# Splitting the edge rows into bf16 parts in the first stage, in rows of 80 columns, and one bf16 product for a bias

## The chip, the cores and the metric

The kernel runs on one core of one Trainium2 chip. The metric is the device time of one execution in microseconds; it was timed three times. A profiled execution beside them gives the trace from which every row below is taken.

## The reference

The input is a graph of 3125 nodes and 100000 directed edges, sorted by destination, with 16 features for each node and 16 for each edge. Four layers follow each other; each takes relu(layernorm(x)) as `h` and adds its result to `x`: a mean-aggregating layer, a graph convolution with three rounds, a sheaf layer and an attention layer.

```python
x = x + L0(h, edge_index); x = x + L1(h, edge_index)
# L2 (sheaf), for each edge, v = relu([h_src, h_dst] @ W1.T + b1) @ W2.T + b2, both ways round;
#   F = I - 2 v v^T / |v|^2 for both; msg = deg-scaled F_s F_d^T h; summed at src and at dst
x = x + L2(h, edge_index)
# L3 (attention)
w_m = (efeat @ W_msg + b_msg).reshape(E, 16, 16)
w_a = (efeat @ W_attn + b_attn).reshape(E, 16, 16)
e1, e2 = w_m * h_src, w_a * h_src
attn = softmax of e2 over the edges of one destination
x = x + segment_sum(e1 * attn, dst).sum(axis=1)
```

`efeat` is the input `edge_attr_16`, of shape 100000 x 16 in float32. It is used in L3 alone and depends on nothing that the kernel computes.

## The kernel before, in words

The program is a row of stages. Each stage is a block of instruction streams, one for each engine it uses, and it ends in a barrier of all engines: a stage starts when the slowest engine of the one before has finished. Inside a stage the order on an engine is the written order, and engines wait for each other by semaphores.

- `stage_pad` (to about 9 us) copies the ids of the edges into padded tables.
- `stage_offsets` (9.3 to 113.2 us) finds for each node where its edges begin. SyncE (SP) loads the last id of each block of 128 edges (L209), TensorE spreads them to all partitions (L229), VectorE (DVE) counts in 25 steps how many lie below each node (L254) and makes block numbers (`block_at`, L256). GpSimd (POOL) then fetches 25 windows of ids with indirect DMAs (L238). VectorE casts them (L258), counts within them (L260) and writes `first` (L262). SP stores it (L216), and loads it back shifted by one (L220) so that VectorE has the degrees (L267). ScalarE (ACT) has no work in this stage. POOL also sets zeros (L234) that SP stores as empty lists (L214).
- `stage_order` (113.8 to 226.3 us) ranks the nodes by their degree; VectorE and ScalarE share the comparisons.
- `stage_adjacency` (226.8 to 609.3 us) builds the adjacency matrix `A` in SBUF. After its index preparation, VectorE makes one-hot operands in 104 groups (L598 and L600), TensorE multiplies them (L621) and ScalarE moves the products to `A` (L634). Beside it, in the same stage, POOL splits the edge features. Each float32 number becomes three bf16 numbers: the high part, the rest after it rounded (middle), and what is then left (low). 98 pieces of 1024 edges are loaded by SP (L502, two buffers), split by four POOL instructions (L550, L553, L555, L558) and stored by SP (L505) to the table `ea_parts` in DRAM. A row of that table has 128 bf16 columns: the high part three times, the middle part twice, the low part once, and 32 columns with three ones and zeros.
- `stage_more_windows`, `stage_layers01` (613.7 to about 979 us).
- `stage_sheaf` (980.9 to about 2340 us) goes through 112 chunks of 1024 edge slots. POOL fetches eight node rows in eight indirect DMAs for each chunk (L1312). TensorE makes the hidden layer and then `v`: the bias is a float32 product of one row, `ones` (1x128) by `b2` (1x256), which is two instructions on TensorE (L1351), followed by eight products with the weights (L1353).
- `stage_attention` (about 2340 to 4094 us) goes through the same 112 chunks. For each, POOL fetches eight `h` rows (L1661) and one piece of `ea_parts` (L1657). TensorE turns the eight 128x128 blocks of that piece by transposes (`turn`, L1685). ScalarE copies them to SBUF (L1753), and TensorE multiplies them with the weights (`weigh`, L1694) and sums messages (L1702). VectorE multiplies and reduces (L1856, L1830, L1872 to L1878, L1838).

## Time and profile before

| what | value |
|---|---|
| median of three runs | 4093.93 us (4089.07 to 4096.86) |
| the profiled execution | 4096.15 us, of which 4094.5 us are the span of the trace |
| TensorE, busy | 2771.4 us (68%) |
| VectorE, busy | 2726.9 us (67%) |
| ScalarE, busy | 990.8 us (24%) |
| GpSimd, busy | 2795.4 us (68%) |
| mean granted TensorE clock | 0.863 of full speed |

The busy shares over the whole span are averages over stages that have little in common. Since each stage ends in a barrier, the profile is read stage by stage: the views by stretches of time show which engine is busy in each, and the timeline shows which instruction ends last.

### The profile page before, as it was taken

Reading aid. Unit: us, or ns where it says so; the run is one execution under the profiler, and the core shown is the slowest. Engines: PE = TensorE matmul, PEld = TensorE weight load, DVE = VectorE, ACT = ScalarE, POOL = GpSimd, SP = SyncE. Lnnn points to the kernel's source line nnn. Section 1 sums busy time; section 2 is a strip of 40 time slices with the busy share of each in tenths; the row PEclk is TensorE's granted clock in tenths of the full one; section 3 lists DMA queues with packets and bytes.
Section 4 is the critical chain, followed back from the end, with each engine's and each line's share of the span. In section 5 each row is a group of like instructions: output and inputs, shape, how many; then the busy total and the mean of one; then the engine's idle time right before and its main releaser. Section 6 shows DMA issues by size and latency. Waiting matters only on the chain. (4 is left out here: it accounts for less than half of the span.)

```text
span 4094.5 us, 58911 instructions
## 1 busy us (share of the span) xinstructions
PE 2771.4 (68%) x15438; PEld 1532.6 (37%) x15496; DVE 2726.9 (67%) x4526; ACT 990.8 (24%) x1853; POOL 2795.4 (68%) x2826
## 2 busy tenths in 40 slices
PE   0026307884598889989998357777777777776773
PEld 0016306773355555555555123333333333332321
DVE  3449502331366665666666289999999999999994
ACT  0415203320122222222222012222222222222220
POOL 2169863443777777777777478888888887777762
PEclk9999998775689998999989678888888888888886
DMA  1011231002566666666666111111111111111110
GB/s 48 17 42 64 93 123 52 13 8 29 125 169 171 163 168 168 165 166 171 168 161 171 40 26 23 23 23 23 23 25 23 23 23 22 22 22 23 21 26 2
DMA packets 182644, 293.25 MB, mean 72 GB/s; under 512 B 85533, under 2 KB 117006, under 8 KB 182431
## 3 DMA queue, kind: packets, MB, share of 16 engines
q0 software_dynamic: 102368, 248.55, 25.1%
q1 hardware_dynamic: 80168, 43.98, 3.9%
q8 instruction: 35, 0.57, 0.1%
q14 instruction: 19, 0.15, 0.0%
q10 hardware_dynamic: 54, 0.00, 0.0%
HBM read 256.72 MB, written 36.44 MB: 72 GB/s over the span
## 5 line engine op out<-in xcount | busy, mean ns | idle before, releaser
L1661 POOL DMA_INDIRECT att_hs<-h_table,att_ids x896 | 1138.7, 1271 | 273.1 <-issue 266.4
L1312 POOL DMA_INDIRECT shf_rows<-sheaf_table,shf_ids x896 | 911.3, 1017 | 298.8 <-issue 287.6
L1702 PE MATMUL att_sum_ps<-att_e,all_const 128*128 x1808 | 973.9, 689 | 137.4 <-DVE att_sum_ps L1838 137.4
L1361 PE MATMUL shf_sum_ps<-shf_rows,shf_spread_msg 128*128 x1792 | 742.3, 551 | 2.8 <-DVE shf_spread_msg L1500 2.8
L1702 PEld LDWEIGHTS att_sum_ps<-att_e,all_const 128*128 128x128 f32 x1808 | 389.8, 222 | 637.5 <-issue 621.5
L1856 DVE TENSOR_TENSOR att_e<-att_w_ps,att_hs 128x1024 f32 x448 | 525.5, 1214 | 37.0 <-issue 37.0
L1768 ACT ACTIVATE att_e<-att_e x224 | 248.2, 1155 | 985.5 <-DVE att_e L1878 985.5
L1694 PE MATMUL att_w_ps<-att_w,att_ea_t 128*128 128x512 bf16 x839 | 258.5, 408 | 293.2 <-DVE att_e L1856 288.5
L1361 PEld LDWEIGHTS shf_sum_ps<-shf_rows,shf_spread_msg 128*128 128x128 f32 x1792 | 339.0, 205 | 225.5 <-issue 78.1
L1479 DVE TENSOR_TENSOR shf_prod<-shf_v_sb,shf_own 128x256 f32 x112 | 48.0, 428 | 375.7 <-ACT shf_squares L1448 375.7
L1878 DVE TENSOR_TENSOR att_e<-att_e x112 | 286.5, 2558 | 3.9
L997 PE MATMUL n_agg_ps<-n_parts,A 128*128 128x48 bf16 (+2 forms) x3125 | 145.8, 210 | 204.2 <-DVE n_parts L1097 203.4
L1830 DVE TENSOR_TENSOR att_e<-att_e x226 | 274.1, 1213 | 1.5 <-ACT att_e L1768 1.5
L1694 PEld LDWEIGHTS att_w_ps<-att_w,att_ea_t 128*128 128x128 bf16 x896 | 74.6, 99 | 446.9 <-DVE att_e L1856 347.9
L1353 PEld LDWEIGHTS shf_v_ps<-shf_W,shf_hidden 128*128 128x128 f32 x1792 | 211.7, 194 | 37.8 <-issue 37.8
L1353 PE MATMUL shf_v_ps<-shf_W,shf_hidden 128*128 128x32 f32 x1792 | 224.1, 280 | 0.0
L997 PEld LDWEIGHTS n_agg_ps<-n_parts,A 128*128 128x128 bf16 x3125 | 144.8, 100 | 205.2 <-issue 173.1
L1441 ACT ACTIVATE shf_hidden<-shf_hid_ps,shf_b 128x512 f32<-128x512 f32 x224 | 141.8, 684 | 226.3 <-PE shf_hid_ps L1343 226.3
L1657 POOL DMA_INDIRECT att_ea<-ea_parts,att_ids x112 | 133.9, 1195 | 66.5 <-issue 31.1
L1334 PE MATMUL shf_turn_ps<-all_const,shf_h_pair 128*128 128x128 f32 x224 | 57.0, 343 | 162.4 <-ACT shf_h_pair L1432 162.2
L621 PE MATMUL adj_ps<-adj_hot_hi,adj_ids 64*128 64x25 bf16 x3200 | 125.2, 221 | 57.8 <-DVE adj_hot_hi L600 57.8
L1445 ACT ACTIVATE shf_v_sb<-shf_v_ps x112 | 43.0, 384 | 476.5 <-PE shf_v_ps L1353 476.5
(337 smaller groups left out, 3737.0 us busy)
## 6 DMA issues: line engine op xcount, KB each, us to landing
ea_parts<-adj_ea_parts SPq DMA_DIRECT2D x98, 256.0 KB
shf_rows<-sheaf_table,shf_ids POOLq DMA_INDIRECT x896
att_hs<-h_table,att_ids POOLq DMA_INDIRECT x896, 2.4
adj_ea<-in_edge_attr SPq DMA_DIRECT2D x98, 64.0 KB, 1.9
sheaf_table<-n_hot SPq DMA_DIRECT2D x25, 204.0 KB, 1.9
chunk_lists<-off_no_lists SPq DMA_DIRECT2D x2, 972.0 KB
shf_flat<-chunk_lists POOLq DMA_DIRECT2D x2, 972.0 KB, 5.6
att_flat<-chunk_lists POOLq DMA_DIRECT2D x2, 972.0 KB, 5.2
```

Source lines behind the costliest of these rows:

```text
L997: mm = pe.matmul(agg_ps[b][:, 0:3 * w], g.A[:, shi, t * P:(t + 1) * P], parts_view(a)[:, shi, :], start=shi == 0, stop=shi == TILES - 1)
L1312: pool.indirect_dma_start(rows[:, q, e, :], None, g.table_d[:], bass.IndirectOffsetOnAxis(ids[:, q, e:e + 1], 0)).then_inc(gathered[q % 2] ...
L1353: mm = pe.matmul(v.rearrange("p (a t d) -> p a t d", a=2, t=CHUNK)[:, :, t, :], hidden[:, t % 4, t // 4, :], W2[:].rearrange("p (a d) -> p ...
L1361: mm = pe.matmul(sum_ps[:, 0:C_NODE - C_IOTA], spread_msg[:, b, t].rearrange("p l d -> p (l d)"), rows[:, bass.ds(k % SETS, 1), t, 2 * D + ...
L1441: act.activation(hidden[:, 2 * half:2 * half + 2].rearrange("p j h e -> p j (h e)"), hid_ps[:, 2 * half:2 * half + 2, 0:2 * P], ACT.Relu, ...
L1661: pool.indirect_dma_start(hs[:, q, e, :], None, g.h_d[:], bass.IndirectOffsetOnAxis(ids[:, q, e:e + 1], 0)).then_inc(gathered[q % 2], 16)
L1694: mm = pe.matmul(w_ps[:, pair % 2, r, :], ea_t[:, b, 2 * pair + r, :], w6[:], start=True, stop=True)
L1702: mm = pe.matmul(sum_ps[:], g.const[:, C_EYE:C_EYE + P], slots(k + 3, r, r + 1).rearrange("p r i a j -> p (r i a j)"), start=False, stop=F ...
L1768: act.activation(e2_rows(k, a, b), e2_rows(k, a, b), ACT.Exp).then_inc(exped, 1)
L1830: dve.tensor_tensor(e1(k + 3, a, b), e1(k + 3, a, b), e2(k + 3, a, b), ALU.mult).then_inc(num_ready, 1)
L1856: dve.tensor_tensor(slots(k, 2 * p, 2 * p + 2).rearrange("p r i a j -> p r i (a j)"), w_ps[:, p % 2].rearrange("p r (i c) -> p r i c", i=D ...
L1878: dve.tensor_tensor(all_slots, all_slots, top.broadcast_to([P, CHUNK + 1, D, D]), ALU.subtract).then_inc(subbed, 1)
```

## The change

There are three parts.

1. The split of the edge features leaves `stage_adjacency` (POOL's and SP's part of it is removed) and goes into `stage_offsets`. The 99968 edges that divide by 128 are laid out as 781 for each partition, and cut into 11 pieces of 71 (128x1136 float32, 582 KB); the last 32 edges are a tail of their own. SP loads all pieces after `lasts_i`. ScalarE writes the high part twice (`high`, 2272 elements in a partition), VectorE subtracts it (`rest`, 1136), ScalarE rounds that (`middle`, 1136), VectorE subtracts it (`low`, 1136), and ScalarE's DMA queue stores the piece (128x5680 bf16, 1.454 MB). The loads have a buffer each. The parts have a ring of 8, so `high` of the pieces 8, 9 and 10 waits until the stores of 0, 1 and 2 have landed. VectorE does its part between `block_at` and the wait for the windows of ids. POOL clears the 16 spare columns of the ring and sets three of them to one. The last wait for the stores stands at the end of ScalarE's part of `stage_order`.
2. A row of the table has 80 columns (`EA_WIDE`): high, high, middle, 16 columns with three ones, low. `turn` makes the same 128 rows of its output out of two overlapping windows of 64 columns for each of the eight rows, and one transpose of 128 columns comes first. The order of the weights' rows (`W_ROWS`) and the constants that choose parts follow the new order.
3. The bias of the sheaf layer is prepared by VectorE at the start of the stage as three bf16 rows, and its product is one bf16 instruction, 3x128 by 3x256.

```diff
@@ stage_offsets
+                for j in range(EA_PIECES):
+                    sp.dma_start(g.ea[:, j], edges_of(ins["edge_attr_16"], j)).then_inc(ea_in[j], 16)
+                sp.dma_start(g.ea_tail[:], ins["edge_attr_16"][P * EA_EACH:E, :]).then_inc(ea_in[EA_PIECES], 16)
...
+                pool.memset(g.tail_parts[:], 0.0).then_inc(ones_set, 1)
+                pool.memset(g.ea_parts[:, :, :, EA_ONES:EA_ONES + D], 0.0).then_inc(ones_set, 1)
...
+                pool.memset(g.ea_parts[:, :, :, EA_ONES:EA_ONES + 3], 1.0).then_inc(ones_set, 1)
...
+                act.wait_ge(ones_set, 4)
+                high(EA_PIECES)
+                for j in range(EA_RING):
+                    high(j)
+                for j in range(EA_PIECES):
+                    middle(j)
+                    if j:
+                        store(j - 1)
+                    if j and j - 1 + EA_RING < EA_PIECES:
+                        act.wait_ge(g.ea_out, 16 * j)
+                        high(j - 1 + EA_RING)
...
+                rest(0)
+                for j in range(EA_PIECES):
+                    rest(j + 1)
+                    low(j)
+                low(EA_PIECES)
                 dve.wait_ge(windows_in, 16 * TILES)
@@ stage_order
+                act.wait_ge(g.ea_out, 16 * (EA_PIECES + 1))
@@ stage_adjacency
-                with pool.Fori(0, EA_PAIRS) as i:
-                    for b in range(2):
-                        split_piece(i * 2 + b, i, b, False)
-                for piece in range(2 * EA_PAIRS, EA_PIECES):
-                    split_piece(piece, piece // 2, piece % 2, True)
@@ stage_sheaf
-                    pe.matmul(v, ones[:], b2[:].rearrange("o a t d -> o (a t d)"), start=True, stop=False, skip_group_check=True)
+                    pe.matmul(v, ones[BIAS_AT:BIAS_AT + 3], b2_bf[BIAS_AT:BIAS_AT + 3], start=True, stop=False,
+                              skip_group_check=True)
...
+                dve.wait_ge(loaded, 16 * SHEAF_LOADS)
+                three, const = slice(BIAS_AT, BIAS_AT + 3), g.const[BIAS_AT:BIAS_AT + 3]
+                for i in range(3):
+                    c.step(dve.tensor_copy(b2_parts[i][three], b2[three]))
+                    if i < 2:
+                        c.step(dve.tensor_tensor(b2[three], b2[three], b2_parts[i][three], ALU.subtract))
@@ stage_attention
+                    pe.transpose(t_ps[:, 0, :], ea[:, b].rearrange("p c k -> p (c k)")[:, 0:P], g.eye_bf[:])
                     for r in range(CHUNK):
-                        mm = pe.transpose(t_ps[:, r, :], ea[:, b, r, :], g.eye_bf[:])
+                        for half in range(2):
+                            mm = pe.transpose(t_ps[half * 4 * D:(half + 1) * 4 * D, r, :], ea[:, b, r, half * D:(half + 4) * D],
+                                              g.eye_bf[:])
```

VectorE in `stage_offsets` before, from the cast of the last ids to the windows of ids:

```order
9 L248 CAST off_lasts<-off_lasts_i 1x784 [waits off_lasts_in]
10 L251 COPY off_lasts_bc<-off_bc 128x392 [waits off_spread_done,off_dve_n]
11 L251 COPY off_lasts_bc<-off_bc 128x392
12 L254 TENSOR_SCALAR off_junk,off_below<-off_lasts_bc,all_const 128x784 [waits off_dve_n] x25
13 L256 CAST off_block_at<-off_below 128x25 [waits off_dve_n]
14 L258 CAST off_window<-off_window_i 128x3200 [waits off_windows_in,off_dve_n]
```

VectorE in the same place after the change (`early_ea` are the loaded pieces, `early_ea_parts` the ring):

```order
13 L320 CAST off_block_at<-off_below 128x25 [waits off_dve_n]
14 L325 TENSOR_TENSOR early_ea<-early_ea,early_ea_parts 128x1136 [waits off_ea_high,off_dve_n]
15 L325 TENSOR_TENSOR early_ea<-early_ea,early_ea_parts 128x1136 [waits off_ea_high]
16 L330 TENSOR_TENSOR early_ea_parts<-early_ea,early_ea_parts 128x71x16 [waits off_ea_mid]
...
34 L330 TENSOR_TENSOR early_ea_parts<-early_ea,early_ea_parts 128x71x16 [waits off_ea_mid]
35 L325 TENSOR_TENSOR early_ea_tail<-early_ea_tail,early_tail_parts 32x16 [waits off_ea_high]
36 L330 TENSOR_TENSOR early_ea_parts<-early_ea,early_ea_parts 128x71x16 [waits off_ea_mid]
37 L330 TENSOR_TENSOR early_tail_parts<-early_ea_tail,early_tail_parts 32x16 [waits off_ea_mid]
38 L338 CAST off_window<-off_window_i 128x3200 [waits off_windows_in]
```

Twenty-two large subtractions (and two of the tail) now stand on VectorE between `block_at` and the cast of the windows.

ScalarE in `stage_offsets`, where it had nothing before, has this after the change:

```order
14 L274 ACTIVATE early_ea_parts<-early_ea 128x71x32 [waits off_ea_in7]
15 L282 ACTIVATE early_ea_parts<-early_ea 128x71x16 [waits off_ea_rest] x2
16 L289 DMA ea_parts<-early_ea_parts 128x5680 [waits off_ea_low]
17 L274 ACTIVATE early_ea_parts<-early_ea 128x71x32 [waits off_ea_in8,early_ea_out]
18 L282 ACTIVATE early_ea_parts<-early_ea 128x71x16 [waits off_ea_rest]
19 L289 DMA ea_parts<-early_ea_parts 128x5680 [waits off_ea_low]
20 L274 ACTIVATE early_ea_parts<-early_ea 128x71x32 [waits off_ea_in9,early_ea_out]
```

The row 17 waits for the store of row 16 to land, and the `middle` of row 18, for which VectorE waits, stands behind it.

TensorE's `turn` in the attention loop, before:

```order
753 L1685 MATMUL att_t_ps<-all_eye_bf,att_ea 128x128 [waits att_ea_t_ready,att_masked]
754 L1685 MATMUL att_t_ps<-all_eye_bf,att_ea 128x128 x7
```

and the same place after the change:

```order
753 L1709 MATMUL att_t_ps<-all_eye_bf,att_ea 128x128 [waits att_ea_t_ready,att_masked]
754 L1712 MATMUL att_t_ps<-all_eye_bf,att_ea 64x128 x16
```

Eight transposes have become 17, sixteen of them half as high; what stands around them is the same.

## Rows read from the trace of the kernel before

**Rows 1.** Busy time in three stretches: PE, PEld, DVE, ACT, POOL; clock, DMA share, GB/s
```profile
281.00:463.80 182.80, 125.22 (x3200) 114.55 (x3200) 180.71 (x208) 90.31 (x200) 167.63 (x143) 1.00 0.19 64
463.80:609.50 145.70, 0.00 (x0) 0.00 (x0) 0.00 (x0) 0.00 (x0) 98.58 (x225) 1.00 0.37 128
2340.00:4094.00 1754.00, 1241.86 (x3545) 522.73 (x3602) 1574.89 (x1583) 394.66 (x564) 1311.90 (x1061) 0.83 0.12 22
```
**Rows 2.** Timeline, ends of both halves of stage_adjacency: start us, duration us, engine, line
```profile
463.20 0.51 ACT L634 ACTIVATE A<-adj_ps 128x400 f32 x1 [1.09 <-PE adj_ps L621]
...
609.79 0.12 POOL L690 MEMSET more_at_i<- 128x25 int32 x1 [2.52 <-POOLq L497]
```
**Rows 3.** Timeline of VectorE in the one-hot loop
```profile
421.71 1.52 DVE L598 TENSOR_TENSOR adj_ids<-adj_lo_t,adj_numbers 128x2048 bf16<-128x2048 bf16 x1
...
423.66 1.21 DVE L598 TENSOR_TENSOR adj_ids<-adj_lo_t,adj_numbers 128x2048 bf16<-128x2048 bf16 x1
...
425.27 1.21 DVE L598 TENSOR_TENSOR adj_ids<-adj_lo_t,adj_numbers 128x2048 bf16<-128x2048 bf16 x1
```
**Rows 4.** Timeline at the start of stage_adjacency
```profile
226.79 0.96 POOL L530 MEMSET adj_ea_parts<- 128x1024 bf16 x1 [14.10 <-POOLq L305]
...
227.04 1.63 DVE L572 COPY adj_at<-all_first 128x25 f32<-128x25 f32 x1 [0.74 <-PEq L305]
```
**Rows 5.** Timeline of stage_offsets
```profile
9.27 1.72 POOL L234 MEMSET off_no_lists<- 128x1944 int32 x1 [8.28 <-POOLq L146]
...
14.67 0.56 DVE L248 CAST off_lasts<-off_lasts_i 1x784 f32<-1x784 int32 x1 [5.14 <-DMA off_lasts_i<-dst_pad]
...
46.27 0.18 DVE L256 CAST off_block_at<-off_below 128x25 int32<-128x25 f32 x1
...
79.94 1.83 DVE L258 CAST off_window<-off_window_i 128x3200 f32<-128x3200 int32 x1 [33.49 <-DMA off_window_i<-dst_pad,off_block_at]
...
91.75 0.38 SPq L216 DMA_DIRECT2D first_pad<-all_first  x1
...
108.92 0.38 SPq L220 DMA_DIRECT2D all_deg<-first_pad  x1
...
113.04 0.19 DVE L267 TENSOR_TENSOR all_deg<-all_deg,all_first 128x25 f32<-128x25 f32 x1 [21.32 <-DMA all_deg<-first_pad]
```
**Rows 6.** Stretch with two 972 KB stores under way (columns of rows 1); a load's landing time
```profile
14.00:16.00 2.00, 0.72 (x1) 0.49 (x2) 0.56 (x1) 0.00 (x0) 0.00 (x0) 1.00 0.92 350
...
adj_ea<-in_edge_attr SPq DMA_DIRECT2D x98, 64.0 KB, 1.9
```
**Rows 7.** Timeline of VectorE: a float32 operation of 1024 elements with two inputs in SBUF
```profile
3000.55 1.22 DVE L1872 TENSOR_TENSOR att_best<-att_e 128x1024 f32 x1
```
**Rows 8.** Page's groups: busy us, mean ns, idle before; and the timeline of one sheaf chunk
```profile
L1312 POOL DMA_INDIRECT shf_rows<-sheaf_table,shf_ids x896 | 911.3, 1017 | 298.8 <-issue 287.6
...
1607.96 1.63 POOL L1312 DMA_INDIRECT shf_rows<-sheaf_table,shf_ids  x1 [0.30 <-issue]
...
1608.87 0.69 PE L1351 MATMUL shf_v_ps<-shf_b,shf_ones 1*128 1x256 f32 x2
```
**Rows 9.** Timeline of one chunk of the attention loop
```profile
3005.37 0.61 PE L1685 MATMUL att_t_ps<-all_eye_bf,att_ea 128*128 128x128 bf16 x8
...
3007.46 0.11 PEld L1694 LDWEIGHTS att_w_ps<-att_w,att_ea_t 128*128 128x128 bf16 x2 [1.66 <-DVE att_e L1856]
...
3008.57 1.01 ACT L1753 ACTIVATE att_ea_t<-att_t_ps 128x1024 bf16 x1
3008.59 0.61 PE L1694 MATMUL att_w_ps<-att_w,att_ea_t 128*128 128x512 bf16 x2 [0.52 <-DVE att_e L1856]
...
3010.19 2.35 DVE L1856 TENSOR_TENSOR att_e<-att_w_ps,att_hs 128x1024 f32 x2
```
**Rows 10.** All transposes of line L1685: nanoseconds min/median/max, first and last start
```profile
L1685 PE MATMUL att_t_ps<-all_eye_bf,att_ea x896: 219/219/314, 2364.6 to 4000.4; 128*128 128x128 bf16 x180
```
**Rows 11.** Busy time in a stretch of stage_layers01, columns as in rows 1
```profile
655.00:675.00 20.00, 15.94 (x69) 12.90 (x67) 5.36 (x12) 9.18 (x14) 8.31 (x11) 0.51 0.17 59
```

More of the change, by code:

```diff
@@ L179, in _, with stage_offsets @@
                 act.wait_ge(x_tail, 16)
-def stage_offsets(nc, g):
+def stage_offsets(nc, g, ins):
     with ExitStack() as ctx:
@@ L204, in stage_offsets, with split_of, edges_of @@
         spare_row = s.sb("spare_row", [1, D])
+        ea_in = [s.sem(f"ea_in{j}") for j in range(EA_PIECES + 1)]
+        ones_set, ea_high, ea_rest, ea_mid, ea_low = map(s.sem, ("ones_set", "ea_high", "ea_rest", "ea_mid", "ea_low"))
+        def split_of(j):
+            if j == EA_PIECES:
+                return g.ea_tail[:], g.tail_parts[0:EA_TAIL]
+            return g.ea[:, j], g.ea_parts[:, j % EA_RING]
+        def edges_of(rows, j):
+            whole = rows[0:P * EA_EACH, :].rearrange("(p c) d -> p c d", p=P)
+            return whole[:, j * EA_PIECE:(j + 1) * EA_PIECE, :]
         with nc.Block() as block:
@@ L256, in _, with rest, low @@
                 c.step(dve.tensor_copy(block_at[:], below[:]))
+                def rest(j):
+                    rows, parts = split_of(j)
+                    dve.wait_ge(ea_high, j + 2 if j < EA_PIECES else 1)
+                    dve.tensor_tensor(rows, rows, parts[..., 0:D], ALU.subtract).then_inc(ea_rest, 1)
+                def low(j):
+                    rows, parts = split_of(j)
+                    dve.wait_ge(ea_mid, j + 1)
+                    dve.tensor_tensor(parts[..., 4 * D:5 * D], rows, parts[..., 2 * D:3 * D], ALU.subtract).then_inc(ea_low, 1)
+                rest(0)
[3 more added lines that the diff above has]
+                low(EA_PIECES)
                 dve.wait_ge(windows_in, 16 * TILES)
@@ L469, in stage_adjacency @@
         numbers = s.sb("numbers", [P, P, NODES], BF16)
-        ea = [s.sb(f"ea{b}", [P, CHUNK, D]) for b in range(2)]
-        ea_rest = s.sb("ea_rest", [P, CHUNK, D])
-        ea_parts = [s.sb(f"ea_parts{b}", [P, CHUNK, P], BF16) for b in range(2)]
-        cleared, split = s.sem("cleared"), s.sem("split")
-        ea_in = [s.sem(f"ea_in{b}") for b in range(2)]
-        ea_out = [s.sem(f"ea_out{b}") for b in range(2)]
         ps = [[s.ps(f"ps{b}{h}", [P, NODES * TILES]) for h in range(2)] for b in range(2)]
@@ L1200, in stage_sheaf @@
         b1 = s.sb("b1", [P, 1])
-        b2 = s.sb("b2", [1, 2, CHUNK, D])
-        ones = s.sb("ones", [1, P])
+        b2 = s.sb("b2", [P, 2 * CHUNK * D])
+        b2_parts = [s.sb(f"b2_part{i}", [P, 2 * CHUNK * D], BF16) for i in range(3)]
+        b2_bf = s.sb("b2_bf", [P, 2 * CHUNK * D], BF16)
+        ones = s.sb("ones", [P, P], BF16)
         zeros = s.sb("zeros", [P, C_NODE - C_IOTA])
@@ L1928 @@
 EA_SETS = 4
+W_ROWS = (0, D, 2 * D, 4 * D, 5 * D, 7 * D)
 LOW = -1.0e30
@@ L1972, in build @@
         stage_pad(nc, g, ins)
-        stage_offsets(nc, g)
-        stage_order(nc, g)
+        with ExitStack() as early:
+            se = Scope(nc, early, "early")
+            g.ea = se.sb("ea", [P, EA_PIECES, EA_PIECE, D])
+            g.ea_parts = se.sb("ea_parts", [P, EA_RING, EA_PIECE, EA_WIDE], BF16)
+            g.ea_tail = se.sb("ea_tail", [EA_TAIL, D])
+            g.tail_parts = se.sb("tail_parts", [EA_TAIL + CHUNK, EA_WIDE], BF16)
+            g.ea_out = se.sem("ea_out")
+            stage_offsets(nc, g, ins)
+            stage_order(nc, g)
         with nc.sbuf_tensor("A", [P, TILES, NP], BF16) as A:
```

114 lines of the change are left out of this document (49 added, 65 removed).

## The prediction

> **What bounds the kernel now.** I read the busy time by stage first, because every stage ends in a barrier and the page's shares mix them. In stage_adjacency the reader sees two halves [rows 1]. Up to 463.8 us VectorE is busy 180.7 of 182.8 us, so it sets the pace of the one-hot loop. From 463.8 to 609.5 us TensorE, VectorE and ScalarE show no instruction at all, while GpSimd is busy 98.6 of 145.7 us: that is the split of the edge features, alone. The timeline gives the borders [rows 2]: the last ScalarE move ends at 463.71, and the next stage's first instruction starts at 609.79. Then I looked at how the halves touch each other [rows 3, 4], at stage_offsets, where the split goes [rows 5 to 7], and at one chunk of each of the two long loops [rows 8 to 10]. In stage_attention VectorE is busy 1574.9 of 1754.0 us [rows 1]; in stage_sheaf the gathers take 911.3 us and the pauses before them 298.8, together 1210 us for 112 chunks, 10.8 us each, which is the length of the loop [rows 8].
>
> **Part 1a, the split leaves stage_adjacency.** The stage then ends with the last move. From 463.71 to a next start takes about 0.6 us (in stage_offsets the last instruction ends at 113.23 [rows 5] and the next stage begins near 113.8). So 609.79 − 464.3 = 145.5 us go. Two smaller gains come before that. VectorE's L598 takes 1.21 us mostly, but one in three takes 1.52 and its group 1.95 instead of 1.61 us (421.71 to 423.66, then to 425.27) [rows 3]. The loop's mean is 180.7 / 104 = 1.737 us. Without GpSimd's split I take 1.61 for all: 104 × 0.127 = 13.2 us. At the stage's start a copy of 25 elements took 1.63 us beside a GpSimd memset [rows 4]; its like without one takes 0.18 (L256 in [rows 5], the same 25 elements), so 1.5 us go. What is late next is VectorE again, and nothing behind it: TensorE and ScalarE are busy 125 and 90 of 183 us [rows 1]. Sum of the stage: **−160 us**. Bounds: −145.5 if the loop gains nothing, −165 if the gathers at the start gain too.
>
> The Trainium skill ("SBUF — State Buffer", section "SBUF: two separate sides") says of the port pair that VectorE and GpSimd share that it is an exclusive lock for a whole instruction. The 1.63 us agree with it. By that rule the stretched L598 are all owed to GpSimd, and the sum stays.
>
> **Part 1b, the split enters stage_offsets.** VectorE gets 22 subtractions of 1136 elements. A float32 operation of 1024 with two SBUF inputs takes 1.22 us [rows 7], so 1.35 each, 29.7 us. They stand between L256 (done at 46.45) and the cast of the windows, L258, where VectorE was idle for 33.49 us [rows 5]. If nothing else held them they would be hidden. Three things do.
>
> First, GpSimd's memsets. L234 takes 1.72 us for 1944 elements, 0.885 ns each [rows 5]; the ring's columns are 8 × 71 × 16 = 9088 elements, 8.0 us, from about 11.1 to 19.1, and the ones 1704, 1.5 us. VectorE's cast of the last ids stood at 14.67 [rows 5], in the middle of that. As [rows 4] show a copy held for the length of a memset, I expect it near 19.5: about +5 us for all that follows. At the low end it isn't held (0), at the high end it waits for both (+6.5).
>
> Second, the ring. Let T be the time at which L256 is done, 46.45 + 5 = 51.5. A store of 1.454 MB runs at about 350 GB/s, the rate of the two 972 KB stores [rows 6], 4.2 us; a small transfer lands in 1.9 [rows 6], so it lands about 6 us after its issue. ScalarE's `high` of 2272 elements takes twice what 1024 take (1.01 us [rows 9]), 2.2, and `middle` 1.1. For each of three pieces ScalarE waits for a landing, does `high`, and only then the `middle` for which VectorE's `low` waits: 6.1 + 2.2 + 1.1 = 9.4 us instead of the 2.7 that VectorE needs for a piece. That is 3 × 6.7 = 20 us more, less the 1.4 of a `rest` that runs ahead: VectorE is through at T + 29.7 + 18.6 = T + 48.3 = 99.8. The windows of ids landed 33.5 us after L256 before; even if each of the 25 gathers were held by half a microsecond beside VectorE's subtractions (one took 1.63 us beside such an operation against 1.02 in the mean [rows 8]) they would be there at T + 46. So L258 moves from 79.94 to about 99.8, +19.9. Loads don't matter: 6.4 MB and the lists take some 25 us at 350 GB/s and are in before T. Bounds: 0 where the stores land so early that no wait is met, +30 where a landing takes 9 us.
>
> Third, the queues' backlog. Seven or eight stores follow the third wait at VectorE's pace of one in 2.7 us, faster than 4.2 us each: 8 × 4.2 = 34 us from T + 33 on end near T + 68, 119. SP's store of `first` (L216 to L220: 91.75 to 108.92, 17 us of tiny pieces [rows 5]) now starts at about 111.6, and shares the engines for the first 8 us; I take +5 (0 to +10). The rest of the stage, from L258 to 113.23, keeps its 33 us. Sum: 99.8 + 33.3 + 5 = 138 instead of 113.2, **+25 us** (bounds 0 and +45). The last wait for the stores, in stage_order, is met long before.
>
> **Part 2, rows of 80 columns.** GpSimd's gather of one piece in attention costs its issue and not its bytes, so nothing changes there. TensorE's `turn` becomes 17 transposes. The eight take 0.61 us [rows 9], 0.219 each and overlapped, and the slowest single one takes 0.314 [rows 10]. Afterwards TensorE waits 1.66 us for VectorE's L1856, and the second pair ends at 3009.20 while VectorE takes it up only at 3010.19 [rows 9]: about 1.5 + 1.0 = 2.5 us of slack. ScalarE's copy of the turned blocks starts at 3008.57, 2.6 us after the turn ended at 3005.98 [rows 9]. Bounds for 17: 17 × 0.056 = 0.95 us, if each goes at the spacing of those eight ((0.61 − 0.22) / 7), and 17 × 0.314 = 5.3 us, if none overlaps with another and the clock is low. I take 1.3, near the row, and VectorE sets the pace as before: **0** (bounds −5 and +246, see the rivals).
>
> The Trainium skill ("TensorE: Matmul & The Clock Gate", section "Weight-path perf modes — Fast Weight Load (FWL) and DoubleRow") says that the fast load of weights is used only for 128 weights that are not float32, and these halves have 64. No row here has a bf16 load of 64 columns. By the rule each half would cost more than half a whole one, which makes the rival below likelier, not the sum.
>
> **Part 3, the sheaf bias.** The two float32 instructions take 0.69 us in a chunk [rows 8]. One bf16 product should take 0.2 to 0.3, so TensorE gains some 0.45 us in each of 112 chunks. But the loop goes at GpSimd's pace, and TensorE's work lies beside it; only the last chunk and chunks at a low clock feel it. **−3 us** (bounds 0 and −50, which is 112 × 0.45). VectorE's eight preparatory steps of at most 0.43 us fall into a wait for the own rows at the stage's start.
>
> **Elsewhere.** TensorE now comes to stage_layers01 without a pause of 146 us. Its granted clock there goes down to 0.51, the lower level of 1.2 GHz, in one stretch of float32 products [rows 11]; whether a shorter rest beforehand shifts such stretches can't be told from here: 0, bounds −5 and +10.
>
> **Sum.** −160.2 + 25 − 3 + 0 = −138.2 us. Against the profiled execution (4096.15 us, its span and 1.65 around it) that is 3957.9; against the median of the runs, 4093.93, it is 3955.7. I say **3956 us**.
>
> **The rivals.**
> - *The split is hidden altogether.* The stores land in 3 to 4 us, the memset doesn't hold the cast, and 29.7 us fit in 33.5. For it: the gap of 33.49 us [rows 5]. Against: the three waits for landings need under 2 us each. Offsets +3 instead of +25: 3957.9 − 22 = 3936.
> - *The first stage costs far more.* Stores at half the rate (strips of 11 KB on 128 partitions beside loads, tiny writes of `first` queued behind 34 us of stores, GpSimd's gathers and VectorE in turn holding each other). Each store's 4.2 us more adds 13 in the ring and 10 to 15 in the backlog: +25 becomes +50, 3983.
> - *TensorE is late in attention (the other side).* The halves don't overlap at all and a `turn` takes 5.3 us: 5.3 − 0.6 − 2.5 = 2.2 us in each chunk, 112 × 2.2 = +246, so 4200. It would be slower than before from 138.2 / 112 = 1.23 us beyond the slack, a turn of 4.3 us or 255 ns for each transpose. For it: each takes 219 ns from start to end even at the full clock [rows 10]. Against: the whole ones overlap down to 56 ns, and the halves wait for nothing between them. A weaker form (a turn of 3.5 us, +0.4 in a chunk) gives +45, 4000.
> - *Nothing moves* would need the tail of 145.7 us to reappear in the first stage, for which no row speaks.
>
> **How the numbers follow.** My case has 0.60 (3942 to 3972 by the bounds of the ring and the backlog taken one at a time), hidden altogether 0.13, first stage far more 0.17, the weaker form of the late TensorE 0.06, the full one 0.04. The range from 3930 to 3990 holds the first three. About 0.2% (8 us) is what a measurement of this kernel can tell from no change. Faster by more: 0.95; within: 0.01; slower: 0.04.
>
> **What would show it.** The profile after should have no stretch with GpSimd alone before the next stage; L598's counterpart near 1.21 us without an exception and a group every 1.61; in stage_offsets ScalarE idle three times on the landing of a store, VectorE's cast of the windows near 100 us and the stage's end near 138; the wait before the loads' first cast near 19 us; in attention an unchanged 14 us for a chunk, with the wait of `weigh` for VectorE shorter by what the turn grew. I am wrong in kind if VectorE waits for `weigh`, and wrong in size if stage_offsets ends before 120 or after 155.

## The result, and the profile after

| what | before | after |
|---|---|---|
| median of the runs timed together | 4092.53 us | 3918.82 us (3906.27 to 3922.45, 4 runs) |
| the profiled execution | 4096.15 us, span 4094.5 | 3919.98 us, span 3918.3 |
| GpSimd busy | 2795.4 us | 2510.4 us |

The ratio is 0.9565 with a 95% interval of 0.9549 to 0.9580: the change saves 174 us, where 138 were forecast and the range ended at 3930. It is faster than the range allows.

Because each stage starts at a barrier, the start of its first instruction in the timeline gives a ledger. "Forecast" is the prediction's term.

| stage | before, us | after, us | difference | forecast |
|---|---|---|---|---|
| ahead of stage_offsets | 9.3 | 9.0 | −0.3 | 0 |
| stage_offsets | 104.5 | 115.8 | +11.3 | +25 |
| stage_order | 113.0 | 112.4 | −0.6 | 0 |
| stage_adjacency | 383.0 | 210.2 | −172.8 | −160 |
| stage_more_windows | 3.9 | 6.1 | +2.2 | 0 |
| stage_layers01 | 367.2 | 371.4 | +4.2 | 0 |
| stage_sheaf | 1358.6 | 1338.5 | −20.1 | −3 |
| stage_attention | 1755.0 | 1755.0 | 0.0 | 0 |
| sum | | | −176.1 | −138.2 |

So three terms were off, all the same way: 13.7 us in stage_offsets, 12.8 in stage_adjacency and 17.1 in stage_sheaf. First stage_adjacency, in the timeline of the changed kernel (start, duration, engine, line):

```profile
288.37 0.22 DVE L606 COPY adj_hi_t<-adj_ps_t 128x128 bf16<-128x128 bf16 x1
289.28 1.23 DVE L612 TENSOR_TENSOR adj_ids<-adj_lo_t,adj_numbers 128x2048 bf16<-128x2048 bf16 x1 [0.70 <-DVE adj_hi_t L606]
290.43 0.36 DVE L614 TENSOR_TENSOR adj_hot_hi<-adj_hi_t,adj_numbers 128x400 bf16<-128x400 bf16 x1
290.70 1.22 DVE L612 TENSOR_TENSOR adj_ids<-adj_lo_t,adj_numbers 128x2048 bf16<-128x2048 bf16 x1
...
444.83 0.36 DVE L614 TENSOR_TENSOR adj_hot_hi<-adj_hi_t,adj_numbers 128x400 bf16<-128x400 bf16 x1
...
446.57 0.51 ACT L648 ACTIVATE A<-adj_ps 128x400 f32 x1 [0.90 <-PE adj_ps L635]
447.35 0.12 POOL L698 MEMSET more_at_i<- 128x25 int32 x1 [176.94 <-ACTq L693]
```

The tail in which GpSimd was alone is gone: the last move to `A` (the L634 of [rows 2]) and the next stage are 0.3 us apart. The loop goes from 289.28 to 445.19, 155.9 us for 104 groups, 1.50 us each. The prediction had 1.61, and the kernel before 1.74. The second operation of a group (L614 here, L600 in the kernel before) isn't in [rows 3]; in the timeline of the kernel before it reads:

```profile
421.20 0.59 DVE L600 TENSOR_TENSOR adj_hot_hi<-adj_hi_t,adj_numbers 128x400 bf16<-128x400 bf16 x1
...
424.79 0.56 DVE L600 TENSOR_TENSOR adj_hot_hi<-adj_hi_t,adj_numbers 128x400 bf16<-128x400 bf16 x1
```

All 104 of these took 0.55 to 0.59 us before the change, and all 104 take 0.36 us after it.

Then stage_offsets, timeline of the changed kernel; its rows answer to [rows 5]:

```profile
10.82 7.67 POOL L259 MEMSET early_ea_parts<- 128x9088 bf16 x1
14.61 4.30 DVE L312 CAST off_lasts<-off_lasts_i 1x784 f32<-1x784 int32 x1 [5.33 <-DMA off_lasts_i<-dst_pad]
...
49.96 0.18 DVE L320 CAST off_block_at<-off_below 128x25 int32<-128x25 f32 x1
...
54.10 0.38 ACTq L289 DMA_DIRECT2D ea_parts<-early_ea_parts  x1
...
59.34 2.10 ACT L274 ACTIVATE early_ea_parts<-early_ea 128x2272 bf16<-128x2272 f32 x1 [5.39 <-DMA ea_parts<-early_ea_parts]
59.35 0.33 ACTq L289 DMA_DIRECT2D ea_parts<-early_ea_parts  x1
...
61.35 1.13 ACT L282 ACTIVATE early_ea_parts<-early_ea 128x1136 bf16<-128x1136 f32 x1
...
62.51 1.34 DVE L330 TENSOR_TENSOR early_ea_parts<-early_ea,early_ea_parts 128x1136 bf16<-128x1136 f32 x1 [4.68 <-ACT early_ea_parts L282]
...
84.51 0.95 POOL L265 DMA_INDIRECT off_window_i<-dst_pad,off_block_at  x1 [0.30 <-issue]
...
88.40 0.15 DVE L330 TENSOR_TENSOR early_tail_parts<-early_ea_tail,early_tail_parts 32x16 bf16<-32x16 f32 x1
...
91.93 1.83 DVE L338 CAST off_window<-off_window_i 128x3200 f32<-128x3200 int32 x1 [3.37 <-DMA off_window_i<-dst_pad,off_block_at]
...
103.75 0.38 SPq L238 DMA_DIRECT2D first_pad<-all_first  x1
...
119.82 0.38 SPq L242 DMA_DIRECT2D all_deg<-first_pad  x1
```

The memset holds VectorE's cast from 14.61 to 18.91, and `block_at` is done at 50.14 instead of 46.45. ScalarE waits three times for a store to land (5.39, then 2.39 and 2.11 us), and VectorE three times for the `middle` behind it (4.68, 2.93, 2.65). VectorE is through at 88.55. But the row at 91.93 says that the cast of the windows then waits another 3.37 us for the windows' data, whose last gather ran from 84.51 to 85.46. The store of `first` takes from 103.75 to 119.82, 16.1 us, no more than the 17.2 of [rows 5].

In stage_sheaf the gathers of the page (group: busy, mean ns of one, idle before) answer to [rows 8], with the new bias product beside them:

```profile
L1323 POOL DMA_INDIRECT shf_rows<-sheaf_table,shf_ids x896 | 890.6, 994 | 299.5 <-issue 290.7
...
L1362 PE MATMUL shf_v_ps<-shf_b_bf,shf_ones x112: 277/278/392, 913.3 to 2092.9; 3*128 3x256 bf16 x112
```

The idle time between gathers is the same (299.5 against 298.8 us); the gathers themselves take 20.7 us less in all. In stage_attention the timeline has the new `turn`, which answers to [rows 9]:

```profile
2917.58 0.22 PE L1709 MATMUL att_t_ps<-all_eye_bf,att_ea 128*128 128x128 bf16 x1
2917.72 0.48 PEld L1712 LDWEIGHTS att_t_ps<-all_eye_bf,att_ea 128*64 128x64 bf16 x16 [0.48 <-issue]
2917.72 0.64 PE L1712 MATMUL att_t_ps<-all_eye_bf,att_ea 128*64 128x128 bf16 x16
```

The 17 transposes last from 2917.58 to 2918.36, 0.78 us, where eight took 0.61. The 16 halves alone take 0.64.

### The profile page after: what moved, and what is told of

It is laid out like the page before. It is cut to its first block and busy times, and to the rows that moved or that the text cites. A ratio compares the mean times of both kernels' runs of the same rounds, so it can differ in the third digit from the quotient of the medians.

```text
span 3918.3 us, 58493 instructions
## 1 busy us (share of the span) xinstructions
PE 2727.3 (70%) x16334; PEld 1504.8 (38%) x16392; DVE 2745.0 (70%) x4558; ACT 1017.3 (26%) x1877; POOL 2510.4 (64%) x2433
## 5 line engine op out<-in xcount | busy, mean ns | idle before, releaser
L1323 POOL DMA_INDIRECT shf_rows<-sheaf_table,shf_ids x896 | 890.6, 994 | 299.5 <-issue 290.7
L1373 PE MATMUL shf_sum_ps<-shf_rows,shf_spread_msg 128*128 x1792 | 712.3, 532 | 2.8 <-DVE shf_spread_msg L1524 2.8
L1373 PEld LDWEIGHTS shf_sum_ps<-shf_rows,shf_spread_msg 128*128 128x128 f32 x1792 | 328.7, 199 | 219.8 <-issue 64.2
L1524 DVE TENSOR_TENSOR shf_spread_msg<-shf_rows,shf_msg 128x1024 f32 x112 | 138.1, 1233 | 29.7 <-DVE shf_msg L1522 25.5
```

Source lines behind the costliest of these rows:

```text
L1323: pool.indirect_dma_start(rows[:, q, e, :], None, g.table_d[:], bass.IndirectOffsetOnAxis(ids[:, q, e:e + 1], 0)).then_inc(gathered[q % 2] ...
L1373: mm = pe.matmul(sum_ps[:, 0:C_NODE - C_IOTA], spread_msg[:, b, t].rearrange("p l d -> p (l d)"), rows[:, bass.ds(k % SETS, 1), t, 2 * D + ...
```

## The experiments

The theory after the result had four parts. In stage_adjacency, GpSimd's split had held VectorE in every group and not in one of three. In stage_offsets, the windows' data and not the ring end the wait. In stage_sheaf, the shorter bias product changes which gathers collide with VectorE. In stage_attention, TensorE has the slack that was read. Each rival stands in the texts below.

Where a stage is untouched its length varies between the traces, and a difference has to be larger than that: stage_offsets as changed 115.7 to 117.6 us (eight traces), stage_adjacency 210.0 to 210.4, stage_attention 1754.5 to 1755.6, and stage_sheaf with the bf16 product 1332.0 to 1340.6 (eleven traces). The kernels `e3`, `e4`, `e10`, `e11` and `e14` were timed once each, so their stage lengths say more than their whole times.

**The bias product, both ways round.** In `e1_f32_bias` the changed kernel has the old product; in `e2_only_bias` the kernel before has the new one and its preparation, and nothing else.

```diff
# e1_f32_bias, from the changed kernel
-                    pe.matmul(v, ones[BIAS_AT:BIAS_AT + 3], b2_bf[BIAS_AT:BIAS_AT + 3], start=True, stop=False,
-                              skip_group_check=True)
+                    pe.matmul(v, ones[:], b2[:].rearrange("o a t d -> o (a t d)"), start=True, stop=False, skip_group_check=True)
```

> The changed kernel with part 3 undone: the sheaf bias is the float32 product 1x128 by 1x256 again. In the changed kernel stage_sheaf took 1338.5 us instead of 1358.6, where 3 less were forecast; its gathers have a mean of 994 ns instead of 1017. Theory A (the shorter bias product moves VectorE's and TensorE's work against GpSimd's gathers, so that fewer gathers are held by VectorE): stage_sheaf comes back to about 1358 us, gathers to a mean near 1017 ns, the whole about 3919 + 20 = 3939 us. Theory B (the stage is shorter for another reason, such as a different phase of the clock or of the DMA queues after the shorter stages ahead): stage_sheaf stays near 1338 us and the whole near 3920 us.

> The kernel before with part 3 alone. Theory A (bias product): stage_sheaf 1338 us, the whole 4092 - 20 = 4072 us. Theory B (something the earlier stages leave behind): stage_sheaf near 1358 us, the whole 4092 us, no change.

The page's group of the gathers, in `e1_f32_bias` and then in `e2_only_bias`:

```profile
L1320 POOL DMA_INDIRECT shf_rows<-sheaf_table,shf_ids x896 | 908.1, 1013 | 299.2 <-issue 287.3 <-ACT shf_ids L1418 11.8
```

```profile
L1315 POOL DMA_INDIRECT shf_rows<-sheaf_table,shf_ids x896 | 885.7, 988 | 299.5 <-issue 293.1 <-ACT shf_ids L1415 6.4
```

| kernel | bias | mean gather, ns | gathers of 1.3 us or more | first to last gather, us | stage_sheaf, us |
|---|---|---|---|---|---|
| before | float32 | 1017 | 49 | 1205.0 | 1358.6 |
| e1 | float32 | 1013 | 47 | 1201.5 | 1354.5 |
| after | bf16 | 994 | 19 | 1184.5 | 1338.5 |
| e2 | bf16 | 988 | 6 | 1180.3 | 1332.5 |

The kernel `e2_only_bias` takes 4076.52 us beside 4103.24 of the kernel before on its chip, a ratio of 0.9940 (0.9920 to 0.9960), and `e1_f32_bias` 3932.77, 0.9588 (0.9570 to 0.9606). Theory A holds: by the stage, the product is worth 26.1 us in the kernel before (1358.6 to 1332.5) and 16.0 in the changed one (1354.5 to 1338.5), and the stages ahead have no part in it. By the whole time the first of these is clear (1 − 0.9940 is 0.6%, 25 us). The second isn't by itself: 0.9588 and the changed kernel's 0.9570 (in `e12_after_again` below) have overlapping intervals, 7 us apart in the middle.

The new product saves 0.41 us of TensorE's time in a chunk, but the gain is not that time. It is GpSimd's. Of the time that gathers take beyond 0.95 us (61.8 us before, 42.6 after), about three quarters belongs to gathers that start while VectorE's multiply of 128x1024 runs. By my count from the starts and ends in the traces it is 47.4 us before and 30.8 after, 47.6 in `e1_f32_bias` and 23.8 in `e2_only_bias`. The gather of 1.63 us in [rows 8] is one of them. The multiply beside it, in the timeline of the kernel before:

```profile
1607.55 1.23 DVE L1500 TENSOR_TENSOR shf_spread_msg<-shf_rows,shf_msg 128x1024 f32 x1 [0.27 <-DVE shf_msg L1498]
```

The gather starts 0.41 us into the multiply and ends 0.81 us after it. So it is in all four traces: 102 gathers before the change, 82 after it, 103 in `e1` and 86 in `e2` start 0.19 to 0.87 us into a multiply, and every one ends 0.81 to 0.83 us after the multiply does. A gather is thus not slowed in proportion but held to the multiply's end, and one that starts early in it loses most. All gathers of 1.3 us or more (49, 19, 47 and 6) started 0.19 to 0.48 us into a multiply. Gathers that start within 5 ns of the multiply's start, or more than 1.1 us into it, aren't held by it. The shorter bias product moves the starts, from the early part of the multiply to the late one or past it.

**Whether a shorter chain always helps.** `e14_no_bias` leaves the bias product out.

> The changed kernel with the bias product of the sheaf layer left out (so the second bias of the sheaf layer is missing from what is computed). With the float32 product (690 ns with its two instructions) 47 and 49 gathers of 896 took 1.3 us or more, with the bf16 one (278 ns) 19, 12 and 6. Theory A (the shorter TensorE's chain, the fewer collide): still fewer long gathers than 19, the gather loop at or under 1184 us. Theory B (only the phase between VectorE's spread multiply and the gathers counts, and it may fall either way): a number that does not follow the chain's length, and more than 19 is as likely as fewer.

Its gathers of 1.3 us or more are 28, their mean 1000 ns, the loop takes 1191.1 us and the stage 1344.7. All four are worse than in any of the eleven traces with the bf16 product (6 to 21 long gathers, a stage of at most 1340.6 us), if by little and in one trace. The 28 also started early in a multiply, 0.19 to 0.60 us into it. So Theory A of that text fails and Theory B fits: the place of VectorE's multiply between two gathers decides, and not how long the chain is. I can't say from the rows which place it settles in for a given chain.

**What held VectorE in stage_adjacency.** Both kernels are the changed one with GpSimd work added beside the loop, on tiles of its own.

```diff
# e3_pool_reads
+                for _ in range(32):
+                    c.step(pool.tensor_copy(xp[:, :, 0:3 * D]..., xa[:]...))
+                    c.step(pool.tensor_tensor(xr[:], xa[:], xp[:, :, 0:D], ALU.subtract))
+                    c.step(pool.tensor_copy(xp[:, :, 3 * D:5 * D]..., xr[:]...))
+                    c.step(pool.tensor_tensor(xp[:, :, 5 * D:6 * D], xr[:], xp[:, :, 3 * D:4 * D], ALU.subtract))
# e4_pool_memsets
+                for _ in range(200):
+                    c.step(pool.memset(xp[:, :, 0:64], 1.0))
```

> The changed kernel with 32 rounds of GpSimd's old four split instructions (same shapes, on a scratch tile, no DMA) beside the one-hot loop of stage_adjacency; the output is not touched by them. In the kernel before VectorE's second instruction of a group (128x400) took 583 ns, in the changed one 360. Theory A (GpSimd's instructions hold the port for VectorE in every group): 583 ns and one in three of the 128x2048 ones at 1.52 us are back, the loop at 1.74 us for a group, the stage 104 x 0.24 = 25 us longer, near 235 us. Rival (the DMAs of the split slowed VectorE): both stay at 360 and 1222 ns, the stage at 210 us.

> The changed kernel with 200 GpSimd memsets (128x512 bf16 elements, scratch tile, write only) beside the one-hot loop of stage_adjacency. If any GpSimd instruction holds VectorE's bf16 operations, memsets of about 0.5 us do so as well: the 128x400 operation rises from 360 ns and the stage from 210 us, by up to 25 us. If only instructions that read SBUF do, all stays at 360 ns, 1222 ns and 210 us.

The timeline of `e3_pool_reads`:

```profile
328.87 1.29 POOL L589 TENSOR_TENSOR adj_xr<-adj_xa,adj_xp 128x128 f32<-128x128 f32 x1
329.80 0.58 DVE L627 TENSOR_TENSOR adj_hot_hi<-adj_hi_t,adj_numbers 128x400 bf16<-128x400 bf16 x1
330.22 0.41 POOL L590 CAST adj_xp<-adj_xr 128x256 bf16<-128x256 f32 x1
330.30 1.41 DVE L625 TENSOR_TENSOR adj_ids<-adj_lo_t,adj_numbers 128x2048 bf16<-128x2048 bf16 x1
330.72 1.29 POOL L592 TENSOR_TENSOR adj_xp<-adj_xr,adj_xp 128x128 bf16<-128x128 f32 x1
```

and that of `e4_pool_memsets`:

```profile
329.80 3.43 POOL L586 MEMSET adj_xp<- 128x512 bf16 x6
329.83 1.22 DVE L619 TENSOR_TENSOR adj_ids<-adj_lo_t,adj_numbers 128x2048 bf16<-128x2048 bf16 x1
330.97 0.36 DVE L621 TENSOR_TENSOR adj_hot_hi<-adj_hi_t,adj_numbers 128x400 bf16<-128x400 bf16 x1
```

With GpSimd's four reading instructions the 128x400 operation takes 0.58 us while they run, as before the change, and stage_adjacency 230.7 us instead of 210.2 (3935.13 us in all). The 32 rounds end at 388.9, before the loop does, so 51 of the 104 groups are held, by 0.4 us each; with no pauses for loads GpSimd holds each of them for longer than the real split did. No DMA is involved. With memsets running without a gap nothing moves: 0.36 us, 1.22 us, 211.1 us, and 3919.81 in all. So it is GpSimd's instructions that read SBUF that held VectorE here, and by the 104 rows of L600 they did so in every group of the kernel before: GpSimd's subtraction in turn takes 1.29 us instead of the 0.43 it took in the tail of the kernel before.

The Trainium skill ("SBUF — State Buffer", section "SBUF: two separate sides") says that a VectorE operation with two SBUF inputs takes the shared port pair only against a GpSimd operation that reads SBUF. These two runs agree with that, by the 0.58 us of the one and the 0.36 us of the other. The held cast of stage_offsets isn't of that kind: it has one input, and a memset held it for 3.7 us.

**The memset in stage_offsets.**

```diff
# e6_late_memsets
+                pool.wait_ge(dve_n, SET + LASTS)
                 pool.memset(g.tail_parts[:], 0.0).then_inc(ones_set, 1)
```

> The changed kernel, with GpSimd's memsets of the ring put behind VectorE's cast of the last ids. In the changed kernel that cast takes 4.30 us (14.61 to 18.91) instead of 0.56. Theory (GpSimd's memset holds the cast): the cast takes 0.56 us again and stage_offsets is 3.7 us shorter, 115.8 to about 112, less what the memsets then take from ScalarE's start (none, its first piece is in before). Rival (the cast waits for the DMA queues that are full of loads): it stays at 4.3 us.

The timeline of `e6_late_memsets`:

```profile
14.95 0.56 DVE L313 CAST off_lasts<-off_lasts_i 1x784 f32<-1x784 int32 x1 [5.27 <-DMA off_lasts_i<-dst_pad]
```

The cast takes 0.56 us again, with the loads in the queues as before, so it was the memset. What comes after the cast isn't held: in this kernel the memset of 7.67 us runs from 15.67 on, beside two copies out of PSUM (1.04 us together) and the first counting steps (1.03 each), and they take as long as they do with GpSimd idle. The stage takes 113.2 us, 2.6 less than 115.8; about a microsecond of the 3.7 went into SP's store of `first`, which took 17.3 us in this execution. The whole, 3922.28 us (ratio 0.9568, 0.9552 to 0.9584), can't be told from the changed kernel's run beside it:

> The changed kernel once more, on the chip of the others, as their reference: stages of 116, 112, 210, 6, 367 to 371 us, and 0.9565 of the time of the kernel before.

That run gave 3922.07 us, 0.9570 (0.9553 to 0.9588), with stages of 115.7, 112.6, 210.1, 6.3 and 368.0 us.

**The ring, and the queued stores.** In `e8_late_high` the three waits for landings move back; each of the first three stores has a semaphore of its own.

```diff
# e8_late_high
-                    if j and j - 1 + EA_RING < EA_PIECES:
-                        act.wait_ge(g.ea_out, 16 * j)
-                        high(j - 1 + EA_RING)
+                    if j in (4, 5, 7):
+                        n = (4, 5, 7).index(j)
+                        act.wait_ge(first_out[n], 16)
+                        high(n + EA_RING)
# e9_both: that, the late memsets, and
+                middle(EA_PIECES)
+                act.wait_ge(windows_in, 16 * TILES)
+                for j in range(EA_PIECES - EA_RING, EA_PIECES + 1):
+                    store(j)
```

> The changed kernel, with ScalarE's waits for the stores 0, 1 and 2 and the three high parts behind them moved from the iterations 1, 2 and 3 to 4, 5 and 7, when those stores have landed. VectorE's three idle stretches on the middle part (4.7, 2.9 and 2.7 us in the changed kernel) should vanish and VectorE be through about 30 us after block_at instead of 38.4. Theory A (the windows of ids bind, since their gathers end at 85.5 and their data land at 91.9): stage_offsets stays within 2 us of 115.8, because the end of the split was not what the cast of the windows waited for. Theory B (the ring binds, as the prediction had it): the stage is 8 us shorter.

> Late memsets, late high parts, and all stores but the first three held back until the windows of ids have landed. In the changed kernel the last gather of ids is issued at 84.5 and they land at 91.9, 6.5 us after it instead of 2.0 before. Theory (the queued stores delay the landing): the landing comes back to about 2.5 us after the last gather, and stage_offsets is 3.7 + 4 = 8 us shorter than the changed kernel's 115.8, about 108, unless the held stores then slow SP's tiny writes of first (15.7 us in the changed kernel), which would give 5 back. The whole 8 us faster than the changed kernel. Rival (the landing is late because GpSimd's gathers were held by VectorE): it stays near 6 us, and the stage at 112.

The timeline of `e8_late_high`:

```profile
79.08 0.15 DVE L333 TENSOR_TENSOR early_tail_parts<-early_ea_tail,early_tail_parts 32x16 bf16<-32x16 f32 x1
91.86 1.83 DVE L341 CAST off_window<-off_window_i 128x3200 f32<-128x3200 int32 x1 [12.62 <-DMA off_window_i<-dst_pad,off_block_at]
```

VectorE is through 28.4 us after `block_at` instead of 38.4, and then waits 12.62 us. The cast starts where it did, and the stage takes 115.5 us. Theory A holds: the ring waits cost nothing. (Its median, 3914.54 us, ratio 0.9544 with 0.9528 to 0.9560, lies a little under the changed kernel's 0.9570, but the intervals overlap, and no stage of its trace shows a gain beyond what they vary by.) The timeline of `e9_both`:

```profile
79.28 0.95 POOL L267 DMA_INDIRECT off_window_i<-dst_pad,off_block_at  x1 [0.30 <-issue]
...
82.17 1.83 DVE L343 CAST off_window<-off_window_i 128x3200 f32<-128x3200 int32 x1 [7.69 <-DMA off_window_i<-dst_pad,off_block_at]
...
93.99 0.38 SPq L239 DMA_DIRECT2D first_pad<-all_first  x1
94.41 17.38 SPq L241 DMA_DIRECT2D first_pad<-off_last_row  x1
123.51 0.38 SPq L243 DMA_DIRECT2D all_deg<-first_pad  x1
```

With the stores held, the windows land 2 us after the end of the last gather, instead of 6.5, and the cast comes 9.8 us earlier. Of these 9.8 us, 3.5 come before the gathers (`block_at` is done at 46.60, by the late memset), 1.7 from gathers that are held less (33.3 us from the start of the first to the end of the last, against 35.0), and 4.5 from the landing. The landing doesn't hang on the other two edits: it is 6.3 to 7.5 us in all ten kernels that have stores in the queues at the last gather, `e6_late_memsets` and `e8_late_high` among them, and 1.95 to 2.05 in the four that have none. So queued stores do delay a gather's landing. Then the eight stores meet SP's store of `first`, which takes 29.5 us instead of 16.1, and the stage is 119.3 us long, 3.5 more than in the changed kernel (3922.70 us in all, ratio 0.9562, 0.9545 to 0.9578). The backlog that the prediction priced at 5 us exists, and costs up to 13; in the changed kernel, where the store of `first` took no longer than before, it had drained by then.

**The stores where nothing waits.** `e13_late_stores` has SP issue the held stores in stage_order, once the ranking keys are in.

```diff
# e13_late_stores, stage_order
+                sp.wait_ge(keys_in, 16)
+                for j in range(EA_PIECES - EA_RING, EA_PIECES):
+                    sp.dma_start(whole[:, j * EA_PIECE:(j + 1) * EA_PIECE, :], g.ea_parts[:, j % EA_RING]).then_inc(g.ea_out, 16)
```

> Late memsets and late high parts as before, and the eight last stores and the tail's issued by SP in stage_order, once the ranking keys have been loaded, where 40 us pass with little for the DMA queues. With the stores held only until the windows of ids had landed, the cast of the windows started at 82.2 instead of 91.9, but SP's store of first then took 29.5 us instead of 15.7 and gave it all back. Theory (only the queued stores were in the way of the tiny writes): the cast starts near 82, first is out in 15.7 us, stage_offsets takes 106 us instead of 115.8 and stage_order stays at 112.5; the whole 10 us faster than the changed kernel, 3911 us where that is 3921. Rival: the stores now stretch stage_order (its rank table is written and read by DMA at its end), and nothing or less than 5 us is won.

Its timeline:

```profile
81.99 1.83 DVE L340 CAST off_window<-off_window_i 128x3200 f32<-128x3200 int32 x1 [7.67 <-DMA off_window_i<-dst_pad,off_block_at]
...
93.81 0.38 SPq L239 DMA_DIRECT2D first_pad<-all_first  x1
...
110.94 0.38 SPq L243 DMA_DIRECT2D all_deg<-first_pad  x1
...
139.82 8.24 SPq L398 DMA_DIRECT2D ea_parts<-early_ea_parts  x8
```

stage_offsets takes 106.5 us and stage_order 113.8: together 7.9 us less than in the changed kernel (228.2), and 2.8 more than before the change (217.5). The median is 3912.77 us against 4105.55 beside it, a ratio of 0.9536 (0.9515 to 0.9556). It has the lowest median of the versions (`e8_late_high` is 1.8 us behind), and by the trace the gain is real; by the clock its interval overlaps with the changed kernel's 0.9570 (0.9553 to 0.9588) by a hair, so I call it likely and not shown.

**TensorE's slack in attention.** The 17 transposes are done twice and four times.

```diff
# e10_turn_twice; e11_turn_four has range(4)
+                    for again in range(2):
                         pe.transpose(t_ps[:, 0, :], ...)
```

> The changed kernel with the 17 transposes of turn done twice, with the same result. They take 0.78 us once at the full clock (one whole, then 16 halves in 0.64 us). By the slack of 2.5 us that the prediction read, 0.8 us more in each of 112 chunks is hidden: attention stays at 1755 us. If TensorE has no slack it grows by 90 us.

> The changed kernel with the 17 transposes of turn done four times. That is 2.4 us more at the full clock and up to 4.8 at the lower one. Slack of 2.5 us: attention grows little in the chunks at full clock, and by 0 to 100 us in all. No slack: +270 us. Slack of more than 2.5: unchanged.

stage_attention takes 1758.4 us with two and 1790.2 with four, against 1755.0 with one (the totals are 3922.36 and 3950.41 us). The stage in the views by windows, changed kernel, two, four:

```profile
2163.30:3918.00 1754.70, 1263.58 (x4553) 526.55 (x4610) 1575.22 (x1583) 394.94 (x564) 1313.89 (x1062) 0.83 0.10 16
2162.30:3920.00 1757.70, 1300.49 (x6514) 574.67 (x6514) 1576.72 (x1583) 396.55 (x564) 1316.96 (x1062) 0.86 0.11 16
2158.60:3948.00 1789.40, 1427.07 (x10322) 696.48 (x10322) 1577.81 (x1583) 395.44 (x564) 1316.90 (x1062) 0.89 0.10 16
```

So 0.8 us more in a chunk costs 3 us in all, and 2.4 us more costs 35. The 35 us aren't spread over the chunks. In the timelines a chunk takes 13.0 us in 86 of 111 cases and 20.5 in the other 25, before and after the change. With four, 62 chunks still take 13.0 and 25 still 20.5; only 24, each the second behind a long one, grow, to between 13.4 and 14.9 us. With two, ten chunks grow, by 0.5 us at most, and one of the long ones. So in most chunks even 2.4 us are hidden, and the slack that the prediction read is there. The second chunk behind a long one has less: of 0.8 us more it shows up to 0.5, of 2.4 us up to 1.9. Two limits of this test: the granted clock rises with the work (0.83, 0.86, 0.89), so it doesn't price the slack at a fixed clock, and it can't tell how much slack is left beyond 2.4 us. The 0.2 us that the change itself added went unnoticed.

## Why the prediction was right or wrong

The time fell outside the range because three terms of the sum were mis-sized to the same side: the loop, the ring with its backlog, and the bias.

- *The tail goes (−145.5).* Right, by mechanism and size (145.8 by the traces).
- *The loop gains 13.2 us.* The first failed step: the price of a group without GpSimd. I compared groups of one stretch of [rows 3] and took the shorter, 1.61 us, for a group without GpSimd. But GpSimd's split ran through the whole stretch; 1.61 was the shorter of two held forms. In it VectorE's 128x400 operation already took 0.58 us where 0.36 is its own time. `e3_pool_reads` brings it back. The loop gained 104 × (1.737 − 1.499) = 24.8 us, 11.6 more than the term.
- *Start of the stage, −1.5.* Right: that copy takes 0.18 us again, and all that stands ahead of the loop is 2.2 us shorter.
- *The memset, +5.* Right: `block_at` moves by 3.7 us, and in `e6_late_memsets` the cast is back at 0.56 us.
- *The ring, +15 beyond that (the cast of the windows at +19.9, 5 of them the memset's).* The second failed step, an overlap that I didn't see. The waits exist, but I put the landing, `high` and `middle` one after the other, 9.4 us for each of three pieces. In the trace ScalarE's queue issues the next store at 59.35, as soon as the wait is over, while `high` and `middle`, which stand before it in the order, run until 62.48. The landing of the next store covers them, and the three stores landed 5.2 to 5.5 us after their issue, not 6.1: so 5.5 and 5.3 us from one wait's end to the next, not 9.4. VectorE was through at T + 38.4 and not T + 48.3 (T is the end of `block_at`). And `e8_late_high` shows that even these waits were free, as the windows of ids came later still: 41.8 us after `block_at` instead of 33.5, 4 of them because the gathers take 35.0 us instead of 31.2 beside VectorE's subtractions, 4 because of the stores in the queues. I had the windows at T + 46 and the ring at T + 48.3, and took the larger.
- *The backlog, +5.* Wrong here (−1): it is over before `first` is stored. `e9_both` shows what it costs when it isn't.
- *Rows of 80 columns, 0.* Right in stage_attention, and the row nearest to the value, 17 × 0.056 = 0.95 us, was nearer than the 1.3 that I took (0.78 measured). What the narrower rows save in the first stage wasn't tried: no run keeps rows of 128 columns there. The rival of a late TensorE is out: it would have begun at a turn of 4.3 us. The Trainium skill ("TensorE: Matmul & The Clock Gate", section "Weight-path perf modes — Fast Weight Load (FWL) and DoubleRow") would make the halves dear in their weight loads. A load of 64 columns mostly shows 106 to 110 ns against 97 to 98 for 128, no less for half the size, as it would have it; but the loads overlap (16 in 0.48 us) and the 16 halves end every 28 ns, so no load is waited for. The measurement decides: no cost.
- *The sheaf bias, −3.* The third failed step, and the largest, 17.1 us. "TensorE's work lies beside GpSimd's" was right, and I took it to exclude a gain. [rows 8] had a gather of 1.63 us in it, and the group's mean of 1017 ns against a median of 949 is 60 us in the stage: GpSimd sets the pace, and part of its time is VectorE's. What moves VectorE moves that part. The stage lost 20.1 us, and the swaps of the product put its share at 16.0 and 26.1. That it fell this way is luck of the phase as far as I can tell: `e14_no_bias` shortens the chain further and loses some of it again.
- *Elsewhere, 0.* stage_layers01 had +4.2 in this execution, and between 364.9 and 374.7 us in twelve others with the same work in that stage, so this is no effect. stage_more_windows takes 6.1 to 6.4 us in all kernels whose stage_adjacency has no tail, and 3.9 in both that have it. What makes these 2.3 us wasn't tried and stays open.
- *The range.* The bounds of the terms that stand in the text (−165, 0, −50) add up to far below 3930. The range was built from the rivals one at a time and left out that several terms could be off to the same side.

## What to carry to other kernels

Where two engines share a port, a row taken while both work is no price of either alone: look for a stretch in which the other engine is idle, and where there is none, give the gain a wide bound. An engine that sets the pace can be slowed by one that doesn't, so a change to the second, even one far off the critical path, can be worth up to what the mean of the first's operations has above their usual time (60 us here, of which 20 came). Which part of it comes depends on where the operations fall against each other, and a shorter chain isn't a safe way to it. And a wait that is about to move has several things queued behind each other; before one is optimised, look which of them comes last now.

## What the runs showed of the hardware

- Transposes of 64 columns into two halves of PSUM partitions follow each other every 28 ns when they alternate between the halves (16 in 0.64 us with the last one's 0.22), where whole ones follow every 56 ns. Sixteen halves take 0.64 us and eight whole ones 0.61, so the split is nearly free in this order; another order wasn't tried.
- Queued stores of 1.45 MB each delay a small gather: its landing goes from 2.0 to 6.5 us; and a store of 3200 pieces of 4 bytes, which takes 16.1 to 17.7 us, took 29.5 behind eight of them.
- GpSimd's memsets leave VectorE's two-input bf16 operations alone (0.36 and 1.22 us beside 200 of them), but hold its cast of int32 to float32 and its small float32 copy until they end (4.30 instead of 0.56 us; 1.63 instead of 0.18).
- A gather of GpSimd that starts 0.19 to 0.87 us into VectorE's float32 multiply of 128x1024 with two inputs in SBUF (1.23 us) ends 0.81 to 0.83 us after the multiply, whenever it started: up to 1.85 us instead of 0.95.
